# Scan of a coupled oscillator: the square of a guess and a product made from it change their stage on ScalarE and VectorE

## The chip, the cores and the metric

The kernel runs on one core of a Trainium2 chip, as one launch. The metric is the device time of that launch in microseconds. The kernel before took 596.07 us as the median of three runs.

## What is computed

The reference is a small transformer block whose first layer is a recurrence. Only the recurrence matters here. For 8 sequences of 256 units it integrates a FitzHugh-Nagumo system over T = 128 steps of fourth-order Runge-Kutta, with a coupling matrix between the units:

```python
def _derivative(q, p, drive, coupling, bias):
    i_couple = jnp.tanh(q) @ coupling.T
    dq = q - q ** 3 / 3.0 - p + drive + i_couple + bias
    dp = EPSILON * (q + ALPHA - BETA * p)
    return (dq, dp)
```

Each step evaluates this derivative at four states, each made from the one before it: q, q + h/2 dq1, q + h/2 dq2, q + h dq3. Then q and p are advanced with the weights 1, 2, 2, 1 and clipped to [-20, 20]. The 128 values of q are the input of a layer norm, a causal attention, a second small attention and a gated feed-forward layer, which come after the recurrence and do not change here.

## The kernel before, in words

The state of one step is small: 256 units by 8 sequences, held as 128 partitions by 16 columns. The scan is a Python loop over `now` = 1 to 128, written out once for each engine; the engines meet at semaphores that count the steps (`coupled`, `tanh_ready`, `square_ready`, `guess_square_ready`, `cube_hi_ready` and so on). There is no planner: the order of the work on an engine is the order in which its instructions stand in that engine's block, and an engine takes its instructions in that order.

A step has four stages, one for each state. All products with the coupling matrix and all sums are matmuls of TensorE that accumulate into PSUM (`state[0]` to `state[3]`; the addends go through scaled identity matrices, so every sum is a matmul as well). To keep float32 precision with 16-bit matmuls, tanh and the cube are split into a high part, made early from a guess of the state, and a low part, the small rest, made when the true state is there. So a stage s goes round this ring:

- ScalarE: `tanh(s, ...)` reads the state (L536, its row is `psum<-psum`), `squared(s, ...)` squares it (L540).
- VectorE: `low_tanh` subtracts the high part (L781, `th_lo`), `cube_low` makes the low part of the cube (L789, a scan instruction, `cubes`). `cube_low` reads `addend`, into whose third slot `less_cube` of ScalarE has put the negative high part of the cube (L549, `addend<-cube_hi`).
- TensorE: products with `th_lo`, then one matmul with `cubes`, which ends the sum of the next state and raises `coupled[s]`. The next tanh waits for that.

Two guesses are made in a step. `guess23` serves states 2 and 3. `guess41` (L847, row `guess<-factor`) serves state 4 and the first state of the next step. From `guess41` come three things:

- ScalarE: `guess_squared(1, ...)` squares it (L544, `guess_square`).
- VectorE: `cube_high(1, ...)` makes the high part of its cube from that square (L784, `cube_hi`). TensorE adds it to state 4 (L1154), and `less_cube(1)` of ScalarE puts it into `addend` for the scan instruction of the fourth stage.
- ScalarE: its tanh is the high part `hi41` (L602, `hi`), for which TensorE waits ahead of the products of state 4 (L1149).

Other work stands between these instructions. On VectorE: `q_both`, `r3_q`, the sums `p_sum1` to `p_sum3` and `p_guess` of the next p (all of line L776, as one helper records them; the trace drops the numbers of buffers, so `p_sum3` is `p_sum<-psum`), and `both_lo`. On ScalarE: 16-bit copies, `both_hi` (L605), `q_16` (L552) and `p_hi` (L555), and from step 33 on a piece of the weights of the last layer (L619). GpSimd prepares the difference of the drive (`x_step`, L487; `back`, L491), pieces of the drive, and the low parts of the weights (`w_lo`, L475). The DMA queues carry none of what the change touches.

Of the kernel before, what the change touches and what calls it, by code (L numbers as in the profile page):

```python
# [81 lines left out]
def fhn_attention_ffn(nc, x_feat, x_tok, cond_feat, cond_row, coupling_t, bias, wq_t, wk_t, wv_t,  # L82
                      wo, gamma, beta, wq2_t, wk2_t, wv2_e, wo2, w_gate_up_t, w_down_t, out):
    with ExitStack() as ctx:
# [427 lines left out]
        def _(act):  # L512
# [26 lines left out]
            def squared(s, of):  # L539
                nc.scalar.activation((square[:, :], addend[:, 0, :, 0], addend[:, 0, :, 0], addend[:, 1, :, 0])[s], of,  # L540
                                     ACT.Square, scale=(by_cube0, by_cube, by_cube, by_cube3)[s]).then_inc(square_ready[s], 1)

            def guess_squared(i, of):
                nc.scalar.activation(guess_square[:, i, :], of, ACT.Square,  # L544
                                     scale=(by_cube, by_guess)[i]).then_inc(guess_square_ready, 1)

            def less_cube(i, now):
                act.wait_ge(cube_hi_ready[i], now)
                nc.scalar.activation(addend[:, i, :, 2], cube_hi[:, i, :], ACT.Copy, scale=-1.0)  # L549
# [17 lines left out]
            for now in range(1, T + 1):  # L567
                q3 = trace[:, now - 2, :] if now > 1 else q_thrice[:, :]
                piece = now - 1 - (T - SPLIT_STEPS)

                if now > 1:
                    act.wait_ge(coupled[3], now - 1)
                else:
                    act.wait_ge(q0_ready, 3)
                tanh(0, state[3])
                squared(0, state[3])
                if now > 1:
                    act.wait_ge(guess23_ready, now - 1)
                guessed = guess23[:, :] if now > 1 else q0[:, :]
                guess_squared(0, guessed)  # L580
                if now > 1:
                    nc.scalar.activation(hi23[:, :], guessed, ACT.Tanh, scale=down).then_inc(hi23_ready, 1)
                act.wait_ge(p_ready, now)
                nc.scalar.activation(p_kept[:, :], p1[:, :], ACT.Copy, scale=NEXT_P)
                if now > 1:
                    act.wait_ge(clip_ready, now - 1)
                nc.scalar.activation(q_16[:, 0, :], q3, ACT.Copy,
                                     scale=1.0 / (3.0 * SHORT_UNIT)).then_inc(q_16_ready[0], 1)
                less_cube(0, now)

                act.wait_ge(act_ready, now)
                tanh(1, q_act)
                squared(1, q_act)
                act.wait_ge(r2_ready, now)
                short(1, r2_q[:, :])
                act.wait_ge(guess41_ready, now)
                guess_squared(1, guess41[:, :])

                act.wait_ge(coupled[1], now)
                tanh(2, state[1])  # L600
                squared(2, state[1])
                nc.scalar.activation(hi41[:, :], guess41[:, :], ACT.Tanh, scale=down_third).then_inc(hi41_ready, 1)  # L602
                less_cube(1, now)
                act.wait_ge(q_both_ready, now)
                nc.scalar.activation(both_hi[:, :], q_both[:, :], ACT.Copy, scale=1.0 / SHORT_UNIT).then_inc(both_hi_ready, 1)  # L605

                act.wait_ge(coupled[2], now)
                tanh(3, state[2])
                squared(3, state[2])
                act.wait_ge(r3_ready, now)  # L610
                short(2, r3_q[:, :])
                if now < T:
                    act.wait_ge(p_guess_ready, now)
                    high_p(now + 1, p_guess[:, :])
                if piece >= 0:
                    if piece * SPLIT_COLS % PART_COLS == 0:
                        act.wait_ge(ffn_in[piece * SPLIT_COLS // PART_COLS], 16)
                    cols = slice(piece * SPLIT_COLS, (piece + 1) * SPLIT_COLS)
                    nc.scalar.activation(w_hi[:, cols], w_ffn[:, cols], ACT.Copy).then_inc(w_hi_done, 1)  # L619
# [113 lines left out]
        def _(dve):  # L733
# [41 lines left out]
            def axpy(dst, a, scalar, b, op1=ALU.add):  # L775
                return stt(out=dst, in0=a, scalar=scalar, in1=b, op0=ALU.mult, op1=op1)  # L776
# [6 lines left out]
            def cube_high(i, of):  # L783
                stt(out=cube_hi[:, i, :], in0=guess_square[:, i, :], scalar=HALF_H / SHORT_UNIT / (1, 3)[i], in1=of, op0=ALU.subtract,  # L784
                    op1=ALU.mult).then_inc(cube_hi_ready[i], 1)
# [32 lines left out]
            for now in range(1, T + 1):  # L818
                q3 = trace[:, now - 2, :] if now > 1 else q_thrice[:, :]

                low_tanh(0, hi41, now)
                dve.wait_ge(square_ready[0], now)
                nc.vector.tensor_scalar(curve[:, :], square[:, :], (CUBE_LIMIT if now > 1 else NO_LIMIT) / 3.0,  # L823
                                        LINEAR / 3.0, ALU.min, ALU.subtract).then_inc(curve_ready, 1)
                if now > 1:
                    clipped(q3, state[3], LOW, q_high).then_inc(clip_ready, 1)
                dve.wait_ge(guess_square_ready, 2 * now - 1)
                cube_high(0, guess23[:, :] if now > 1 else q0[:, :])
                if now > 1:
                    dve.wait_ge(clip_ready, now - 1)  # L830
                else:
                    dve.wait_ge(curve_ready, 1)
                nc.vector.tensor_tensor(poly[:, :], curve[:, :], q3, ALU.mult).then_inc(poly_ready, 1)  # L833
                dve.wait_ge(poly_ready, now)
                dve.wait_ge(coupled[0], now)
                nc.vector.tensor_tensor(q_act, state[0], poly[:, :], ALU.subtract).then_inc(act_ready, 1)  # L836
                nc.vector.tensor_tensor(q2, state[0], poly[:, :], ALU.subtract).then_inc(q2_ready, 1)  # L837
                dve.wait_ge(q_16_ready[0], now)
                axpy(q_lo[:, :], q3, 1.0 / (3.0 * SHORT_UNIT), q_16[:, 0, :], ALU.subtract).then_inc(q_lo_ready, 1)
                dve.wait_ge(q2_ready, now)  # L840
                axpy(r2_q[:, :], q3, -BACK / 3.0, q2).then_inc(r2_ready, 1)

                low_tanh(1, hi23, now)
                if now == 1:
                    dve.wait_ge(factors_set, 2)
                cube_low(1, factor1[:, :, :], now)
                axpy(guess41[:, :], q2, 6.0, q3, ALU.subtract).then_inc(guess41_ready, 1)  # L847
                axpy(p_sum1[:, :], q3, NEXT_Q[0] / 3.0, p_kept[:, :]).then_inc(booked[0], 1)
                dve.wait_ge(booked[0], 2 * now - 1)
                axpy(p_sum2[:, :], q2, NEXT_Q[1], p_sum1[:, :]).then_inc(booked[0], 1)  # L850
                dve.wait_ge(guess_square_ready, 2 * now)
                cube_high(1, guess41[:, :])

                low_tanh(2, hi23, now)
                cube_low(2, factor2, now)
                axpy(q_both[:, :], state[1], 2.0, q2).then_inc(q_both_ready, 1)
                dve.wait_ge(booked[0], 2 * now)
                axpy(r3_q[:, :], r2_q[:, :], -BACK, state[1]).then_inc(r3_ready, 1)
                axpy(p_sum3[:, :], state[1], NEXT_Q[2], p_sum2[:, :]).then_inc(booked[1], 1)
                if now < T:  # L860
                    dve.wait_ge(booked[1], now)
                    axpy(p_guess[:, :], guess41[:, :], NEXT_Q[3] / 3.0, p_sum3[:, :]).then_inc(p_guess_ready, 1)
                dve.wait_ge(both_hi_ready, now)
                axpy(both_lo[:, :], q_both[:, :], 1.0 / SHORT_UNIT, both_hi[:, :], ALU.subtract).then_inc(both_lo_ready, 1)

                low_tanh(3, hi41, now)
                cube_low(3, factor3, now)
                if now < T:
                    dve.wait_ge(back_ready, 2 * now)
                    axpy(p_next[:, :], state[2], 2.0 * NEXT_Q[3], p_sum3[:, :]).then_inc(p_next_ready, 1)  # L870
                    dve.wait_ge(p_hi_ready, now + 1)
                    axpy(guess23[:, :], state[2], 4.0, back[:, :]).then_inc(guess23_ready, 1)
                    dve.wait_ge(p_next_ready, now)
                    clipped(p1[:, :], p_next[:, :], P_LOW, p_high).then_inc(p_ready, 1)
                    low_p(now + 1)
# [547 lines left out]
```

## Time and profile before

| | us |
|---|---|
| Time before, median of 3 runs | 596.07 |
| lowest and highest of the 3 | 595.36, 598.54 |
| the profiled execution, its own time | 595.3 |
| its span, from the first to the last instruction | 593.5 |
| busy in the span: TensorE matmul | 544.2 (92%) |
| VectorE | 529.4 (89%) |
| ScalarE | 422.7 (71%) |
| GpSimd | 118.9 (20%) |

The durations of the rows include the way of an instruction's result to memory, and the next instruction of the engine starts before that is over. So the busy shares of VectorE and TensorE run up to 9 tenths in every slice of the scan although each of their instructions waits for something of another engine in turn. What tells more is the time from the start of one instruction to the start of the next in the timeline, and which instructions have to be over before the next tanh. In the rows PE is TensorE, DVE VectorE, ACT ScalarE, POOL GpSimd.

### The profile page before, as it was taken

Reading aid. Unit: us, or ns where it says so; the run is one execution under the profiler, and the core shown is the slowest. Engines: PE = TensorE matmul, PEld = TensorE weight load, DVE = VectorE, ACT = ScalarE, POOL = GpSimd, SP = SyncE. Lnnn points to the kernel's source line nnn. Section 1 sums busy time; section 2 is a strip of 40 time slices with the busy share of each in tenths; the row PEclk is TensorE's granted clock in tenths of the full one; section 3 lists DMA queues with packets and bytes.
Section 4 is the critical chain, followed back from the end, with each engine's and each line's share of the span. In section 5 each row is a group of like instructions: output and inputs, shape, how many; then the busy total and the mean of one; then the engine's idle time right before and its main releaser. Section 6 shows DMA issues by size and latency. Waiting matters only on the chain.

```text
span 593.5 us, 34446 instructions
## 1 busy us (share of the span) xinstructions
PE 544.2 (92%) x13399; PEld 490.3 (83%) x13399; DVE 529.4 (89%) x3821; ACT 422.7 (71%) x2785; POOL 118.9 (20%) x446
## 2 busy tenths in 40 slices
PE   3999999999999999999999999999999989998997
PEld 2888888888888888888888888888888875787897
DVE  6999999999999999999999999999999985846675
ACT  3777777777778777777787778777777763445563
POOL 7211121112212221222122212221111140000000
PEclk9999999999999999999999999999999999979999
DMA  5000000000000111100000000000000000000002
GB/s 168 22 23 22 22 22 23 22 22 22 23 23 22 39 39 40 40 4 6 4 4 4 4 4 6 4 4 4 4 4 6 5 2 1 1 0 2 1 1 71
DMA packets 6531, 10.95 MB, mean 18 GB/s; under 512 B 1744, under 2 KB 3040, under 8 KB 6368
## 3 DMA queue, kind: packets, MB, share of 16 engines
q1 hardware_dynamic: 6368, 8.76, 4.9%
q8 instruction: 105, 1.72, 1.2%
q14 instruction: 58, 0.48, 0.3%
HBM read 7.70 MB, written 1.05 MB: 15 GB/s over the span
## 4 chain that ended last, share of the span: by engine, by line
DVE 79%; PE 16%; issue 3%; ACT 1%; DMA 0%; ACTq 0%; DVEq 0%
DVE cubes L789 12%; DVE th_lo L781 10%; DVE p_sum L776 8%; DVE cube_hi L784 5%; DVE guess L776 5%; DVE r_q L776 5%; DVE p L807 4%; DVE psum L836 4%; DVE p_lo L776 4%; DVE p_guess L776 4%; DVE poly L833 3%; DVE trace L807 3%; DVE curve L823 2%; PE psum L1313 2%; PE psum L1314 2%
## 5 line engine op out<-in xcount | busy, mean ns | idle before, releaser
L1069 PE MATMUL psum<-hi,c_lo 128*128 128x8 f16 x2048 | 156.0, 171 | 2.7 <-DVE c_lo L769 2.7
L1069 PE MATMUL psum<-hi,c_hi 128*128 128x8 f16 x2048 | 155.8, 171 | 0.0
L1069 PE MATMUL psum<-th_lo,c_hi 128*128 128x8 f16 x2048 | 133.7, 173 | 0.3
L1069 PEld LDWEIGHTS psum<-hi,c_lo 128*128 128x128 f16 x2048 | 126.1, 106 | 2.8 <-DVE c_lo L769 2.8
L1073 PE MATMUL psum<-resid,km 128*128 128x16 f16 x1024 | 108.8, 183 | 21.0 <-DVE p_lo L776 4.2
L1073 PE MATMUL psum<-q,km 128*128 128x16 f16 x768 | 111.5, 190 | 12.5 <-DVE q_lo L776 0.4
L1069 PEld LDWEIGHTS psum<-hi,c_hi 128*128 128x128 f16 x2048 | 121.5, 104 | 0.0
L536 ACT ACTIVATE psum<-psum 128x16 f32<-128x16 f32 x512 | 85.9, 168 | 47.7 <-PE psum L1073 34.9
L1073 PE MATMUL psum<-p_hi,km 128*128 128x16 f16 x896 | 113.1, 182 | 0.0
L1073 PE MATMUL psum<-p_lo,km 128*128 128x16 f16 x896 | 113.1, 182 | 0.0
L1069 PEld LDWEIGHTS psum<-th_lo,c_hi 128*128 128x128 f16 x2048 | 94.6, 106 | 13.0 <-DVE th_lo L781 0.2
L491 POOL TENSOR_TENSOR back<-x_step,factor 128x16 f32<-128x16 f32 x127 | 28.7, 226 | 359.3 <-DVE factor L837 359.3
L1073 PE MATMUL psum<-cubes,km 128*128 128x16 f16 x512 | 99.3, 194 | 0.0
L1073 PEld LDWEIGHTS psum<-resid,km 128*128 128x128 f16 x1024 | 67.0, 105 | 31.6 <-DVE p_lo L776 27.2
L1073 PE MATMUL psum<-cube_hi,km 128*128 128x16 f16 x512 | 92.6, 181 | 0.0
L781 DVE TENSOR_TENSOR th_lo<-psum,hi 128x16 f16<-128x16 f32 x512 | 88.2, 172 | 0.2 <-ACT psum L536 0.2
L1073 PEld LDWEIGHTS psum<-q,km 128*128 128x128 f16 x768 | 66.9, 104 | 25.5 <-ACT q L552 23.5
L544 ACT ACTIVATE guess_square<-guess 128x16 f32<-128x16 f32 x255 | 55.2, 216 | 29.2 <-DVE guess L776 24.6
L1073 PEld LDWEIGHTS psum<-p_hi,km 128*128 128x128 f16 x896 | 73.9, 104 | 0.0
L540 ACT ACTIVATE addend<-psum 128x16 f32<-128x16 f32 x384 | 73.8, 192 | 0.0
L1073 PEld LDWEIGHTS psum<-p_lo,km 128*128 128x128 f16 x896 | 73.8, 104 | 0.0
L789 DVE TENSOR_TENSOR_SCAN cubes<-psum,addend 128x48 f16<-128x48 f32 x256 | 65.1, 254 | 0.0
(211 smaller groups left out, 1730.6 us busy)
## 6 DMA issues: line engine op xcount, KB each, us to landing
w_ffn<-in_w_gate_up_t SPq DMA_DIRECT2D x8, 256.0 KB, 2.8
w_ffn<-in_w_down_t SPq DMA_DIRECT2D x4, 256.0 KB, 2.8
xt<-in_x_tok SPq DMA_DIRECT2D x4, 256.0 KB, 3.0
hm<-in_cond_row SPq DMA_DIRECT2D x4, 256.0 KB, 3.8
out_y<-xt SPq DMA_DIRECT2D x8, 128.0 KB, 1.7
qtok<-in_x_feat SPq DMA_DIRECT2D x1, 896.0 KB, 4.7
ct<-in_coupling_t SPq DMA_DIRECT2D x1, 256.0 KB, 2.5
wqt<-in_wq_t SPq DMA_DIRECT2D x1, 256.0 KB, 5.1
```

Source lines behind the costliest of these rows:

```text
L491: nc.gpsimd.tensor_tensor(back[:, :], x_step[:, :], q2, ALU.subtract).then_inc(back_ready, 1)
L536: nc.scalar.activation(th, of, ACT.Tanh, scale=(down_third, down, down, down_twice)[s]).then_inc(tanh_ready[s], 1)
L540: nc.scalar.activation((square[:, :], addend[:, 0, :, 0], addend[:, 0, :, 0], addend[:, 1, :, 0])[s], of, ACT.Square, scale=(by_cube0, by_ ...
L544: nc.scalar.activation(guess_square[:, i, :], of, ACT.Square, scale=(by_cube, by_guess)[i]).then_inc(guess_square_ready, 1)
L776: return stt(out=dst, in0=a, scalar=scalar, in1=b, op0=ALU.mult, op1=op1)
L781: nc.vector.tensor_tensor(th_lo[:, s % 2, :], th, hi[:, :], ALU.subtract).then_inc(lo_ready[s], 1)
L784: stt(out=cube_hi[:, i, :], in0=guess_square[:, i, :], scalar=HALF_H / SHORT_UNIT / (1, 3)[i], in1=of, op0=ALU.subtract, op1=ALU.mult).the ...
L789: nc.vector.tensor_tensor_scan(cubes[:, s - 1, :, :].rearrange("p n k -> p (n k)"), factor.rearrange("p n k -> p (n k)"), addend[:, s // 3 ...
L807: return stt(out=dst, in0=raw, scalar=unit[:, low:low + 1], in1=high[:, :], op0=ALU.max, op1=ALU.min)
L836: nc.vector.tensor_tensor(q_act, state[0], poly[:, :], ALU.subtract).then_inc(act_ready, 1)
L1069: return mm(state[s][:, m * B:(m + 1) * B], part[:, k, m * P:(m + 1) * P], moving[:, k * B:(k + 1) * B], start=start, stop=stop)
L1073: return mm(state[s], diag[:, which, :], moving, start=False, stop=stop)
```

## The change

In the second stage, ScalarE no longer waits for `guess41` and no longer squares it, and VectorE no longer makes `cube_hi`. Both are done in the third stage. On ScalarE the order from tanh(2) on is now: tanh, square, the square of the guess, `hi41`, `both_hi`, `less_cube`, and then tanh(3); `less_cube` has changed places with `both_hi`. On VectorE `cube_high` stands behind `p_sum3` and ahead of `p_guess`. The arithmetic is the same, and no instruction is added or removed.

```diff
--- before.py
+++ after.py
@@ -593,16 +593,15 @@
                 squared(1, q_act)
                 act.wait_ge(r2_ready, now)
                 short(1, r2_q[:, :])
-                act.wait_ge(guess41_ready, now)
-                guess_squared(1, guess41[:, :])
-
                 act.wait_ge(coupled[1], now)
                 tanh(2, state[1])
                 squared(2, state[1])
+                act.wait_ge(guess41_ready, now)
+                guess_squared(1, guess41[:, :])
                 nc.scalar.activation(hi41[:, :], guess41[:, :], ACT.Tanh, scale=down_third).then_inc(hi41_ready, 1)
-                less_cube(1, now)
                 act.wait_ge(q_both_ready, now)
                 nc.scalar.activation(both_hi[:, :], q_both[:, :], ACT.Copy, scale=1.0 / SHORT_UNIT).then_inc(both_hi_ready, 1)
+                less_cube(1, now)
 
                 act.wait_ge(coupled[2], now)
                 tanh(3, state[2])
@@ -848,8 +847,6 @@
                 axpy(p_sum1[:, :], q3, NEXT_Q[0] / 3.0, p_kept[:, :]).then_inc(booked[0], 1)
                 dve.wait_ge(booked[0], 2 * now - 1)
                 axpy(p_sum2[:, :], q2, NEXT_Q[1], p_sum1[:, :]).then_inc(booked[0], 1)
-                dve.wait_ge(guess_square_ready, 2 * now)
-                cube_high(1, guess41[:, :])
 
                 low_tanh(2, hi23, now)
                 cube_low(2, factor2, now)
@@ -857,6 +854,8 @@
                 dve.wait_ge(booked[0], 2 * now)
                 axpy(r3_q[:, :], r2_q[:, :], -BACK, state[1]).then_inc(r3_ready, 1)
                 axpy(p_sum3[:, :], state[1], NEXT_Q[2], p_sum2[:, :]).then_inc(booked[1], 1)
+                dve.wait_ge(guess_square_ready, 2 * now)
+                cube_high(1, guess41[:, :])
                 if now < T:
                     dve.wait_ge(booked[1], now)
                     axpy(p_guess[:, :], guess41[:, :], NEXT_Q[3] / 3.0, p_sum3[:, :]).then_inc(p_guess_ready, 1)
```

## Rows read from the trace of the kernel before

**Rows 1.** The page: its head, and the chain that ended last, by engine and line.
```profile
span 593.5 us, 34446 instructions
...
DVE 79%; PE 16%; issue 3%; ACT 1%; DMA 0%; ACTq 0%; DVEq 0%
DVE cubes L789 12%; DVE th_lo L781 10%; DVE p_sum L776 8%; DVE cube_hi L784 5%; DVE guess L776 5%; DVE r_q L776 5%; DVE p L807 4%; DVE psum L836 4%; DVE p_lo L776 4%; DVE p_guess L776 4%; DVE poly L833 3%; DVE trace L807 3%; DVE curve L823 2%; PE psum L1313 2%; PE psum L1314 2%
```

**Rows 2.** Timeline of ScalarE, the first and last of 512 tanh: start, length, instruction.
```profile
10.48 0.16 ACT L536 ACTIVATE psum<-psum 128x16 f32<-128x16 f32 x1
...
480.41 0.17 ACT L536 ACTIVATE psum<-psum 128x16 f32<-128x16 f32 x1
```

**Rows 3.** Timeline of all engines, step 109, from its cube_hi(0) to the next tanh(0).
```profile
408.53 0.16 DVE L784 SCALAR_TENSOR_TENSOR cube_hi<-guess_square,guess 128x16 f16<-128x16 f32 x1
...
408.77 0.21 ACT L549 ACTIVATE addend<-cube_hi 128x16 f32<-128x16 f16 x1
...
409.55 0.25 DVE L776 SCALAR_TENSOR_TENSOR guess<-factor,trace 128x16 f32<-128x16 f32 x1
...
409.69 0.21 PE L1073 MATMUL psum<-cubes,km 128*128 128x16 f16 x1
...
409.72 0.25 POOL L487 TENSOR_TENSOR x_step<-xn 128x16 f32<-128x16 f32 x1
...
409.83 0.22 ACT L544 ACTIVATE guess_square<-guess 128x16 f32<-128x16 f32 x1 [0.25 <-DVE guess L776]
...
409.95 0.17 ACT L536 ACTIVATE psum<-psum 128x16 f32<-128x16 f32 x1
...
410.08 0.18 DVE L784 SCALAR_TENSOR_TENSOR cube_hi<-guess_square,guess 128x16 f16<-128x16 f32 x1
...
410.08 0.22 ACT L602 ACTIVATE hi<-guess 128x16 f16<-128x16 f32 x1
...
410.17 0.17 DVE L781 TENSOR_TENSOR th_lo<-psum,hi 128x16 f16<-128x16 f32 x1
...
410.26 0.26 DVE L789 TENSOR_TENSOR_SCAN cubes<-psum,addend 128x48 f16<-128x48 f32 x1
...
410.29 0.22 ACT L549 ACTIVATE addend<-cube_hi 128x16 f32<-128x16 f16 x1
...
410.43 0.15 DVE L776 SCALAR_TENSOR_TENSOR q_both<-psum,factor 128x16 f32<-128x16 f32 x1
410.50 0.16 DVE L776 SCALAR_TENSOR_TENSOR r_q<-r_q,psum 128x16 f32<-128x16 f32 x1
...
410.57 0.21 PE L1073 MATMUL psum<-cubes,km 128*128 128x16 f16 x1
410.57 0.17 DVE L776 SCALAR_TENSOR_TENSOR p_sum<-psum,p_sum 128x16 f32<-128x16 f32 x1
...
410.61 0.22 ACT L605 ACTIVATE both_hi<-q_both 128x16 f16<-128x16 f32 x1
...
410.78 0.17 DVE L776 SCALAR_TENSOR_TENSOR p_guess<-guess,p_sum 128x16 f32<-128x16 f32 x1
...
410.82 0.17 ACT L536 ACTIVATE psum<-psum 128x16 f32<-128x16 f32 x1
...
410.96 0.17 PE L1073 MATMUL psum<-cube_hi,km 128*128 128x16 f16 x1
411.02 0.17 DVE L781 TENSOR_TENSOR th_lo<-psum,hi 128x16 f16<-128x16 f32 x1
...
411.66 0.17 ACT L536 ACTIVATE psum<-psum 128x16 f32<-128x16 f32 x1 [0.24 <-PE psum L1073]
```

**Rows 4.** Timeline of all engines, step 67, a cube_hi beside a GpSimd instruction.
```profile
255.11 0.32 POOL L475 TENSOR_TENSOR w_lo<-w_ffn,w_hi 128x64 fp32r<-128x64 f32 x1
...
255.21 0.25 DVE L784 SCALAR_TENSOR_TENSOR cube_hi<-guess_square,guess 128x16 f16<-128x16 f32 x1
...
255.50 0.23 ACT L549 ACTIVATE addend<-cube_hi 128x16 f32<-128x16 f16 x1
```

## The prediction

> **What bounds the kernel now.** I read the page's chain first, then the timeline. The profiled execution took 595.3 us around a span of 593.5 us, so 1.8 us lie outside, and the median of the runs shown is 0.8 us more. The chain gives VectorE 79% of the span and a cube_hi line of its own 5% [rows 1]. That invites the thought that a VectorE instruction taken out of a stage shortens it. The timeline says something narrower. The 512 tanh of the scan run from 10.48 to 480.41 us [rows 2], four to each of 128 steps, and the time between neighbouring tanh is the length of a stage. Subtracting all of them gives means over the steps: from tanh(1) to tanh(2), the second stage, 0.888 us; from tanh(2) to tanh(3), the third, 0.873 us; from tanh(3) to the next tanh(0) 0.846 us. The second takes 0.85 to 0.87 us in 59 steps, 0.88 or 0.89 in 51 and more in the rest; the third 0.86 or 0.87 us in 107.
>
> Step 109 shows what a stage is made of [rows 3]. In the third, tanh(2) starts at 409.95, th_lo at 410.17, the scan instruction that makes cubes at 410.26, TensorE's last matmul (of cubes) at 410.57, tanh(3) at 410.82. The fourth has the same ring: tanh 410.82, th_lo 411.02, next tanh 411.66. What stands beside this ring costs nothing until a ring instruction has to queue behind it. So the question is what stands in front of th_lo and tanh in the engines' queues, before and after.
>
> **What is removed from the second stage.** On ScalarE, guess_square leaves the place in front of tanh(2). In step 109 it starts at 409.83, when guess41 (409.55, 0.25 long) has landed, and tanh(2) follows 0.12 us behind, 0.26 us after the cubes matmul of 409.69 [rows 3]. Where ScalarE is free, the shortest such distance in the 128 steps is 0.24 us, and the mean time from tanh(1) to that matmul is 0.621 us. The second stage then comes to 0.861 us instead of 0.888: 128 x 0.027 = **3.5 us won**.
>
> On VectorE, cube_hi leaves the place in front of th_lo. It starts at 410.08 and th_lo at 410.17, 0.22 us after tanh(2); in the fourth stage, with nothing in front, the distance is 0.20 [rows 3]. So 0.02 us of the third stage is released, and more in some ten steps where cube_hi is stretched to 0.25 us beside a GpSimd instruction [rows 4]. This changes the third stage only if the rest of it still ends at the cubes matmul.
>
> **What is added to the third stage, ScalarE.** The new order is tanh(2), square, guess_square, hi, both_hi, less_cube, tanh(3). guess_square has its input long before tanh(2), so it runs at once. It pushes hi (now at 410.08, 0.13 after tanh(2), 0.22 long) back by about 0.12 us, so it lands at 0.47, and TensorE asks for it only behind the cubes matmul, 0.62 after tanh(2) [rows 3]. Cost nothing; without that cover it would be 0.12 us. both_hi waits for q_both as before.
>
> **What is added to the third stage, VectorE.** All times are from tanh(2). th_lo 0.20, the scan 0.09 later, q_both 0.17, r_q 0.07 and p_sum3 0.07 after that [rows 3]: p_sum3 starts at 0.60. cube_hi now stands behind it. Its wait for guess_square (started at about 0.13, 0.22 long) is over by 0.4, so only the spacing of two VectorE instructions counts. Nearest rows: 0.07 from r_q to p_sum3; the far end is 0.21, the distance from p_sum3 to p_guess, which needs p_sum3's result [rows 3]. cube_hi needs nothing of p_sum3's, so I take 0.07: it starts at **0.67**. It sits in the hole that p_guess leaves anyway: p_guess could start at 0.81, and cube_hi holds VectorE to about 0.76 (0.09 from cube_hi to th_lo in the row). Cost nothing on VectorE; if the hole were not there, both_lo and p_guess would be some 0.1 us later, still in front of a tanh(3) that is late already.
>
> The price is on ScalarE. less_cube needs cube_hi, and it is queued **in front of** tanh(3). From cube_hi to less_cube the rows give 0.21 (410.08 to 410.29), 0.24 (408.53 to 408.77) and 0.29 with the stretched one; the shortest way from any VectorE instruction to ScalarE beside them is 0.18 (q_both to both_hi) [rows 3, 4]. I take 0.21: less_cube starts at 0.88. Behind it comes tanh(3), 0.12 later as tanh(2) behind guess_square: **1.00 us**, where cubes would have allowed 0.85. Behind tanh(3) on ScalarE stand its square and the two conversions of that stage, and on the other engines th_lo, the last scan and the matmuls of the fourth state wait for it, so the whole fourth stage moves. That stage cannot give the time back: tanh(3) to th_lo to scan to matmul to tanh(0) is its whole length. TensorE's cube_hi product stands at 410.96, 1.01 after tanh(2) [rows 3]; cube_hi lands at 0.85, so that wait adds nothing.
>
> **The sum.** Third stage: 128 x (1.00 - 0.873) = 16.3 us lost. Second: 3.5 won. Net 12.8 us slower: 608.1 beside the profiled 595.3, and **608.9 us** beside the median 596.07, 2.1% more. With both unknown distances short (0.06 and 0.18) tanh(3) comes at 0.96: 11.1 - 3.5 gives 603.7. With cube_hi held to 0.21 behind p_sum3 it comes at 1.14: 34.2 - 3.5 gives 626.8.
>
> One page would put cube_hi later. The rows show r_q and p_sum3, both of which read the PSUM state, 0.07 us apart [rows 3]. The Trainium skill (Perfetto Trace Analysis, Optimizing Scalar/DVE Operations) charges a VectorE instruction about 125 ns of engine time when it reads PSUM, about 60 when it reads SBUF; this trace disagrees, as 0.07 fits the smaller figure. By the page the sum would be about 616 us (rival C).
>
> **Rivals.**
> A, faster: cube_hi and less_cube both fit beside the ring, and only the two releases are left, 3.5 us and 128 x (0.873 - 0.855) = 2.3 us: 590.3 us. For it: VectorE has the hole, ScalarE is idle between both_hi and tanh(3). Against: less_cube must start 0.12 before 0.85, so cube_hi would have to start by 0.52 after tanh(2), before even r_q has started (0.53). Chance 0.07. Between (cube_hi at 0.55 to 0.59, tanh(3) at 0.88 to 0.92) loss and win cancel to within 0.5%: chance 0.05.
> B, slower by more: GpSimd stretches cube_hi in its new place as it does in the old one. The row has cube_hi 0.25 long, starting 0.10 after a GpSimd instruction, and less_cube 0.29 behind it [rows 4]; tanh(3) would come at 1.08, and the sum is 26.5 - 3.5, or 619.1 us. Decided by whether GpSimd works between 0.67 and 0.85 after tanh(2). Against: its last instruction of step 109 starts at 409.72 and ends 0.02 after tanh(2) [rows 3]. Chance 0.10. The Trainium skill (SBUF — State Buffer, Who interferes with whom) says that a VectorE instruction with two SBUF inputs contends with a GpSimd instruction that reads SBUF; the stretched row agrees.
> C, slower by some more: p_sum3, with its PSUM operand, holds VectorE longer than r_q did, and cube_hi starts 0.055 us later, between my 0.07 and the far row's 0.21: 7 us more, 615.9 us. The 0.07 of the row speaks against it. Chance 0.10.
>
> **How the numbers follow.** The forecast has 0.68. 0.5% (3 us) is about what a measurement of this kernel can tell from no change. Slower by more: 0.68 + 0.10 + 0.10 = 0.88; the same 0.05; faster 0.07. The range runs from 603, the short distances, to 620, which takes in B and C; outside are A, the cancelling cases and a cube_hi held up to p_guess's place.
>
> **What would show it.** In the profile after: tanh(2) to tanh(3) about 1.00 us, tanh(1) to tanh(2) 0.86, the other two stages as now; cube_hi 0.67 after tanh(2) and 0.17 long; ScalarE idle some 0.1 us in front of less_cube in every step, put down to cube_hi; guess_square no longer waiting for guess41. Wrong if tanh(3) starts 0.25 after the cubes matmul as before, if cube_hi starts before 0.55 or after 0.75, or if the fourth stage gets shorter.

## The result, and the profile after

The changed kernel takes 612.76 us (median of four runs) against 595.72 us for the kernel before: the ratio is 1.0308, 95% interval 1.0272 to 1.0343. It is slower, by 17.0 us where 12.8 us were forecast.

The page of the changed kernel, its head and the chain that ended last, which answer to [rows 1]:

```profile
span 610.8 us, 34446 instructions
...
PE 44%; DVE 40%; ACT 11%; issue 4%; DMA 0%; ACTq 0%; DVEq 0%
PE psum L1072 15%; PE psum L1068 15%; DVE cubes L788 8%; DVE th_lo L780 8%; ACT psum L536 5%; ACT addend L549 5%; DVE p L806 4%; DVE p_lo L775 4%; DVE p_sum L775 2%; DVE guess L775 2%; DVE cube_hi L783 2%; DVE r_q L775 2%; PE psum L1312 2%; PE psum L1313 2%; PE psum L1314 2%
```

The count of instructions is the same, the span 17.3 us longer. ScalarE has come into the chain with 11% (1% before), half of it tanh and half `addend` (L549), the instruction of `less_cube`. That TensorE's part of this chain went from 16% to 44% is not the price: in the fastest kernel below it is 46%.

The timeline of step 109, which answers to [rows 3] (start, length, instruction; VectorE and TensorE lines have moved up by one):

```profile
425.51 0.21 PE L1072 MATMUL psum<-cubes,km 128*128 128x16 f16 x1
...
425.75 0.17 ACT L536 ACTIVATE psum<-psum 128x16 f32<-128x16 f32 x1 [0.35 <-PE psum L1072]
...
425.83 0.19 ACT L540 ACTIVATE addend<-psum 128x16 f32<-128x16 f32 x1
...
425.90 0.22 ACT L544 ACTIVATE guess_square<-guess 128x16 f32<-128x16 f32 x1
...
425.95 0.17 DVE L780 TENSOR_TENSOR th_lo<-psum,hi 128x16 f16<-128x16 f32 x1
...
426.00 0.22 ACT L601 ACTIVATE hi<-guess 128x16 f16<-128x16 f32 x1
...
426.05 0.26 DVE L788 TENSOR_TENSOR_SCAN cubes<-psum,addend 128x48 f16<-128x48 f32 x1
...
426.23 0.15 DVE L775 SCALAR_TENSOR_TENSOR q_both<-psum,factor 128x16 f32<-128x16 f32 x1
...
426.29 0.16 DVE L775 SCALAR_TENSOR_TENSOR r_q<-r_q,psum 128x16 f32<-128x16 f32 x1
...
426.37 0.21 PE L1072 MATMUL psum<-cubes,km 128*128 128x16 f16 x1
426.37 0.17 DVE L775 SCALAR_TENSOR_TENSOR p_sum<-psum,p_sum 128x16 f32<-128x16 f32 x1
...
426.41 0.22 ACT L603 ACTIVATE both_hi<-q_both 128x16 f16<-128x16 f32 x1 [0.19 <-DVE q_both L775]
...
426.45 0.16 DVE L783 SCALAR_TENSOR_TENSOR cube_hi<-guess_square,guess 128x16 f16<-128x16 f32 x1
...
426.57 0.18 DVE L775 SCALAR_TENSOR_TENSOR p_guess<-guess,p_sum 128x16 f32<-128x16 f32 x1
...
426.65 0.22 ACT L549 ACTIVATE addend<-cube_hi 128x16 f32<-128x16 f16 x1
...
426.77 0.17 ACT L536 ACTIVATE psum<-psum 128x16 f32<-128x16 f32 x1
426.84 0.22 ACT L540 ACTIVATE addend<-psum 128x16 f32<-128x16 f32 x1
...
426.98 0.17 DVE L780 TENSOR_TENSOR th_lo<-psum,hi 128x16 f16<-128x16 f32 x1
...
427.09 0.26 DVE L788 TENSOR_TENSOR_SCAN cubes<-psum,addend 128x48 f16<-128x48 f32 x1
...
427.64 0.17 ACT L536 ACTIVATE psum<-psum 128x16 f32<-128x16 f32 x1 [0.27 <-PE psum L1072]
```

From tanh(2) at 425.75 on: th_lo 0.20 later, the scan instruction 0.30, the cubes matmul 0.62. So the fourth state's ring could have gone on at 426.62, 0.25 behind that matmul, as in the kernel before (matmul 410.57, tanh 410.82 in [rows 3]). But tanh(3) starts at 426.77. On ScalarE both_hi starts at 426.41, and the next instruction is less_cube at 426.65: it had to wait for cube_hi, which VectorE started at 426.45, 0.70 after tanh(2), right behind p_sum (p_sum3, at 426.37). tanh(3) follows 0.12 behind less_cube.

The mean lengths of the four stages, each from the subtraction of all 128 steps' tanh rows (us):

| from | tanh(0) | tanh(1) | tanh(2) | tanh(3) | 
|---|---|---|---|---|
| to | tanh(1) | tanh(2) | tanh(3) | next tanh(0) |
| before | 1.071 | 0.888 | 0.873 | 0.846 |
| changed | 1.069 | 0.867 | 1.023 | 0.863 |
| 128 x the difference | -0.3 | -2.7 | +19.2 | +2.2 |

The sum is 18.4 us over the scan. What comes after the last tanh took 113.1 us before and 111.5 us now, although the change does not touch it. In the scan the granted TensorE clock is 1.00 in both profiles, the upper of its two levels; in the stretch behind it, part of which runs at the lower level, its mean is 0.95 before and 0.98 now. The profiles of the other twelve kernels go the same way: with 0.95 this stretch takes 113.1 to 113.7 us, with 0.97 112.7 to 113.1, with 0.98 110.6 to 111.5. So those 1.6 us are no effect of the change.

One view would have misled. The group of less_cube on ScalarE (busy, mean ns, idle time before it and what ended it):

```profile
L549 ACT ACTIVATE addend<-cube_hi 128x16 f32<-128x16 f16 x256 | 55.1, 215 | 4.1 <-DVE cube_hi L783 0.4
```

Only 4.1 us of idle time stand before 256 of these, and 0.4 of it is put down to cube_hi. The length of both_hi's row, 0.22 us, reaches almost up to less_cube's start, so the engine counts as busy while nothing could be issued. The wait is seen from start to start: 0.24 us from both_hi to less_cube, where the same two instructions stand 0.12 apart when cube_hi is there long before (in the kernel below in which only these two are swapped). The wait is therefore about 0.12 us in every step.

### The profile page after: what moved, and what is told of

Its sections match the earlier page's. It is cut to its first block, busy times and chain, and to the rows that moved or that the text cites. A ratio compares the mean times of both kernels' runs of the same rounds, so it can differ in the third digit from the quotient of the medians.

```text
span 610.8 us, 34446 instructions
## 1 busy us (share of the span) xinstructions
PE 542.2 (89%) x13399; PEld 489.0 (80%) x13399; DVE 525.3 (86%) x3821; ACT 408.0 (67%) x2785; POOL 118.7 (19%) x446
## 4 chain that ended last, share of the span: by engine, by line
PE 44%; DVE 40%; ACT 11%; issue 4%; DMA 0%; ACTq 0%; DVEq 0%
PE psum L1072 15%; PE psum L1068 15%; DVE cubes L788 8%; DVE th_lo L780 8%; ACT psum L536 5%; ACT addend L549 5%; DVE p L806 4%; DVE p_lo L775 4%; DVE p_sum L775 2%; DVE guess L775 2%; DVE cube_hi L783 2%; DVE r_q L775 2%; PE psum L1312 2%; PE psum L1313 2%; PE psum L1314 2%
## 5 line engine op out<-in xcount | busy, mean ns | idle before, releaser
L1072 PE MATMUL psum<-cubes,km 128*128 128x16 f16 x512 | 100.7, 197 | 0.0
L540 ACT ACTIVATE addend<-psum 128x16 f32<-128x16 f32 x384 | 76.5, 199 | 0.0
L788 DVE TENSOR_TENSOR_SCAN cubes<-psum,addend 128x48 f16<-128x48 f32 x256 | 65.7, 257 | 0.0
L552 ACT ACTIVATE q<-r_q 128x16 f16<-128x16 f32 x256 | 55.3, 216 | 3.9 <-DVE r_q L775 0.7
```

Source lines behind the costliest of these rows:

```text
L552: nc.scalar.activation(q_16[:, s, :], of, ACT.Copy, scale=1.0 / SHORT_UNIT).then_inc(q_16_ready[s], 1)
L788: nc.vector.tensor_tensor_scan(cubes[:, s - 1, :, :].rearrange("p n k -> p (n k)"), factor.rearrange("p n k -> p (n k)"), addend[:, s // 3 ...
L1072: return mm(state[s], diag[:, which, :], moving, start=False, stop=stop)
```

## The experiments

Twelve kernels ran, each beside runs of the kernel before (594.3 to 595.8 us). The queue theory is the prediction's: tanh(3) is late because it stands behind less_cube in ScalarE's queue, and less_cube waits for cube_hi. Its rivals say that VectorE's new order or TensorE's sum is what holds the stage. The table has their times and the mean lengths of the stages in their profiles (us); the first stage, from tanh(0) to tanh(1), is 1.07 us in all of them.

| kernel | us | ratio to before, 95% interval | tanh(1)-(2) | (2)-(3) | (3)-(0) |
|---|---|---|---|---|---|
| less_cube on GpSimd | 604.5 | 1.0169 (1.0144 to 1.0195) | 0.870 | 0.867 | 0.942 |
| less_cube on VectorE | 601.0 | 1.0111 (1.0086 to 1.0137) | 0.867 | 0.866 | 0.918 |
| VectorE's half alone | 617.7 | 1.0401 (1.0373 to 1.0429) | 0.888 | 1.032 | 0.861 |
| cube_hi later | 640.7 | one run | 0.867 | 1.233 | 0.861 |
| cube_hi earlier | 605.3 | 1.0193 (1.0151 to 1.0234) | 0.867 | 0.969 | 0.858 |
| cube_hi and less_cube earlier | 593.7 | 0.9989 (0.9965 to 1.0013) | 0.868 | 0.889 | 0.852 |
| before, only the two copies swapped | 600.3 | 1.0090 (1.0055 to 1.0124) | 0.888 | 0.895 | 0.861 |
| ScalarE's half alone | 622.6 | one run | 0.865 | 1.120 | 0.846 |
| GpSimd, cube_hi earlier | 601.4 | 1.0112 (1.0085 to 1.0139) | 0.870 | 0.867 | 0.929 |
| VectorE, cube_hi earlier | 601.8 | 1.0118 (1.0085 to 1.0151) | 0.867 | 0.870 | 0.924 |
| the same with one wait | 593.1 | 0.9953 (0.9935 to 0.9972) | 0.871 | 0.868 | 0.853 |
| before, with a second wait | 605.6 | 1.0164 (1.0140 to 1.0187) | 0.891 | 0.878 | 0.920 |

**less_cube off ScalarE, on GpSimd.**

```diff
-                less_cube(1, now)
...
+                pool.wait_ge(cube_hi_ready[1], now)
+                nc.gpsimd.tensor_scalar(addend[:, 1, :, 2], cube_hi[:, 1, :], -1.0, None, ALU.mult).then_inc(less_ready, 1)
...
                 low_tanh(3, hi41, now)
+                dve.wait_ge(less_ready, now)
                 cube_low(3, factor3, now)
```

> The changed kernel with less_cube(1) taken off ScalarE and given to GpSimd; VectorE's order stays as changed, with one more wait in front of its last scan instruction. Queue theory (tanh(3) is late because it is queued on ScalarE behind less_cube, which waits for cube_hi): tanh(3) comes 0.86 us after tanh(2) instead of 1.02, the fourth stage goes back to 0.846, in all 128 x (0.163 + 0.017) = 23 us less than the changed kernel's 612.8: 589.5 us, about 1% under the kernel before. VectorE rival (cube_hi in its new place pushes the low parts back): 613 us, the third stage still 1.02. TensorE rival (the fourth state's sum waits for cube_hi or hi): 613 us as well.

**less_cube off ScalarE, on VectorE behind both_lo.**

```diff
-                less_cube(1, now)
...
+                dve.wait_ge(cube_hi_ready[1], now)
+                nc.vector.tensor_scalar(addend[:, 1, :, 2], cube_hi[:, 1, :], -1.0, None, ALU.mult).then_inc(less_ready, 1)
                 low_tanh(3, hi41, now)
+                dve.wait_ge(less_ready, now)
                 cube_low(3, factor3, now)
```

> The changed kernel with less_cube(1) taken off ScalarE and made by VectorE itself, behind both_lo, where VectorE waits for tanh(3). Queue theory: the instruction starts at about 1.00 us after tanh(2) and th_lo of the fourth stage at 1.06, so it just fits: 589.5 us, at most 3 us more if it does not quite. VectorE rival: one more instruction on VectorE in the stage, 613 us or more.

In both, the third stage is 0.867 us, as the queue theory says and neither rival does: VectorE's cube_hi stands where the change put it, TensorE's work is the same, and 20 us of the loss are gone. But the totals missed by 15 and 12 us, because the fourth stage grew to 0.942 and 0.918. The GpSimd run, timeline of step 109:

```profile
418.67 0.16 DVE L789 SCALAR_TENSOR_TENSOR cube_hi<-guess_square,guess 128x16 f16<-128x16 f32 x1
...
418.83 0.17 ACT L543 ACTIVATE psum<-psum 128x16 f32<-128x16 f32 x1
...
418.91 0.19 ACT L547 ACTIVATE addend<-psum 128x16 f32<-128x16 f32 x1
418.92 0.26 POOL L481 TENSOR_SCALAR addend<-cube_hi 128x16 f32<-128x16 f16 x1 [1.13 <-DVE cube_hi L789]
...
419.03 0.17 DVE L786 TENSOR_TENSOR th_lo<-psum,hi 128x16 f16<-128x16 f32 x1
...
419.22 0.26 DVE L794 TENSOR_TENSOR_SCAN cubes<-psum,addend 128x48 f16<-128x48 f32 x1
```

The scan instruction at 419.22 starts 0.19 behind th_lo instead of 0.10. GpSimd's product started 0.09 us after cube_hi had ended (418.83) and ended at 419.18. That would explain this kernel, not the VectorE one, and is taken up below.

**One half of the change without the other.** VectorE's half, with less_cube behind both_hi (against the changed kernel):

```diff
+                act.wait_ge(guess41_ready, now)
+                guess_squared(1, guess41[:, :])
                 act.wait_ge(coupled[1], now)
                 tanh(2, state[1])
                 squared(2, state[1])
-                act.wait_ge(guess41_ready, now)
-                guess_squared(1, guess41[:, :])
```

> The changed kernel with guess_square put back into the second stage: VectorE's half of the change and the new place of less_cube alone. Queue theory: the second stage is 0.888 us again instead of 0.867 (2.7 us more), the third stays at 1.02: 615.5 us. If the move of guess_square were the cause of the loss: about 596 us.

ScalarE's half, from the kernel before:

```diff
-                act.wait_ge(guess41_ready, now)
-                guess_squared(1, guess41[:, :])
                 act.wait_ge(coupled[1], now)
                 tanh(2, state[1])
                 squared(2, state[1])
+                act.wait_ge(guess41_ready, now)
+                guess_squared(1, guess41[:, :])
```

> The kernel before with ScalarE's half alone: guess_square behind the square of the third stage, cube_hi still ahead of th_lo on VectorE. Queue theory, on the other queue: cube_hi waits for guess_square until 0.40 us after tanh(2), th_lo stands behind it and starts at 0.49 instead of 0.22, tanh(3) at 1.15: 35 us lost, 3.5 won in the second stage, 627 us.

VectorE's half with less_cube's new place carries the whole loss of the third stage, and the second stage is back at 0.888. The total, 617.7 us, is 2 us above the forecast, as the third stage came to 1.032 and not 1.02. ScalarE's half alone makes the same kind of loss in the other queue; its timeline:

```profile
434.23 0.17 ACT L536 ACTIVATE psum<-psum 128x16 f32<-128x16 f32 x1 [0.35 <-PE psum L1072]
...
434.37 0.22 ACT L544 ACTIVATE guess_square<-guess 128x16 f32<-128x16 f32 x1
...
434.62 0.17 DVE L783 SCALAR_TENSOR_TENSOR cube_hi<-guess_square,guess 128x16 f16<-128x16 f32 x1 [0.24 <-ACT guess_square L544]
...
434.71 0.17 DVE L780 TENSOR_TENSOR th_lo<-psum,hi 128x16 f16<-128x16 f32 x1
...
435.35 0.17 ACT L536 ACTIVATE psum<-psum 128x16 f32<-128x16 f32 x1
```

cube_hi waits for guess_square until 0.39 after tanh(2), and th_lo stands behind it at 0.48. The forecast 627 us was 4 us too high, as tanh(3) came at 1.12 and not at 1.15.

**cube_hi one place later, and earlier.** Later:

```diff
-                dve.wait_ge(guess_square_ready, 2 * now)
-                cube_high(1, guess41[:, :])
...
                 axpy(p_guess[:, :], guess41[:, :], NEXT_Q[3] / 3.0, p_sum3[:, :]).then_inc(p_guess_ready, 1)
+                dve.wait_ge(guess_square_ready, 2 * now)
+                cube_high(1, guess41[:, :])
```

> The changed kernel with cube_hi one place later on VectorE, behind p_guess. Queue theory: cube_hi starts at 0.91 us after tanh(2) instead of 0.69, less_cube at 1.12, tanh(3) at 1.24: the third stage grows by the whole 0.22 us, 128 x 0.22 = 28 us, 640 us. VectorE rival (only the number of instructions in the stage counts): 613 us.

Earlier (the same two lines, from behind p_sum3 to directly behind `cube_low(2, factor2, now)`):

> The changed kernel with cube_hi earlier on VectorE, directly behind the scan instruction of the third stage and ahead of q_both; ScalarE's order as changed. Queue theory: cube_hi at 0.47 us after tanh(2), q_both 0.10 later than now, both_hi at 0.76, less_cube right behind it at 0.87, tanh(3) at 0.99 instead of 1.02: 4 us less, 608.6 us. VectorE rival (more work ahead of the sums): 613 us or more.

The third stage follows cube_hi one for one when it goes later (a single run): 0.21 us more, 27 us, as the queue theory said, while the number of instructions on VectorE is the same. When it goes earlier, both_hi, which also stands in front of tanh(3), becomes the limit: 0.969 us, and 605.3 us where 608.6 were expected.

**cube_hi earlier, and less_cube ahead of both_hi** (against the run just above).

```diff
+                less_cube(1, now)
                 act.wait_ge(q_both_ready, now)
                 nc.scalar.activation(both_hi[:, :], q_both[:, :], ACT.Copy, scale=1.0 / SHORT_UNIT).then_inc(both_hi_ready, 1)
-                less_cube(1, now)
```

> As the run with cube_hi directly behind the scan instruction, and less_cube ahead of both_hi on ScalarE. Queue theory: less_cube at 0.68 us after tanh(2), both_hi at 0.79, tanh(3) close behind it at 0.91: 14 us less than the changed kernel, 598 us. For the 0.017 us of the fourth stage: if a square that comes close behind a tanh that itself stands close behind another instruction is the cause, the fourth stage is still 0.86; if it is TensorE starting again after a longer wait for the q copy, it is 0.85, as that wait is shorter here.

```profile
410.80 0.15 DVE L783 SCALAR_TENSOR_TENSOR cube_hi<-guess_square,guess 128x16 f16<-128x16 f32 x1
...
410.98 0.22 ACT L549 ACTIVATE addend<-cube_hi 128x16 f32<-128x16 f16 x1 [0.19 <-DVE cube_hi L783]
...
411.11 0.20 ACT L604 ACTIVATE both_hi<-q_both 128x16 f16<-128x16 f32 x1
...
411.21 0.16 ACT L536 ACTIVATE psum<-psum 128x16 f32<-128x16 f32 x1
```

tanh(3) comes 0.10 behind both_hi and 0.89 after tanh(2); the total is 593.7 us, no different from before. So the change with another order of the same instructions costs nothing: what was lost lay in the order alone. The forecast, 598 us, was 4 us too high: tanh(3) came at 0.89 and not at 0.91, and the fourth stage is 0.852 and not 0.86. That is the length which the expectation named for TensorE's longer wait, a question taken up below.

**Only the swap of less_cube and both_hi, in the kernel before.**

```diff
-                less_cube(1, now)
                 act.wait_ge(q_both_ready, now)
                 nc.scalar.activation(both_hi[:, :], q_both[:, :], ACT.Copy, scale=1.0 / SHORT_UNIT).then_inc(both_hi_ready, 1)
+                less_cube(1, now)
```

> The kernel before with one part of the change alone: less_cube behind both_hi instead of ahead of it. Queue theory: less_cube needs nothing late here but takes ScalarE's time behind both_hi: 0.67 + 0.11 = 0.78 us after tanh(2), tanh(3) at 0.90 instead of 0.873: 3 us, and 2 us for the fourth stage if the close-behind square is its cause: 600.5 us. If ScalarE had room there: 595.7 us.

600.3 us, as expected. This part of the change costs by itself: nothing waits here, there is just one more instruction between both_hi and tanh(3).

**Why the fourth stage is longer in the changed kernel.** In the kernel before, the square behind tanh(3) is 0.19 us long and starts 0.080 behind it (step 109, the square and the scan instruction):

```profile
410.90 0.19 ACT L540 ACTIVATE addend<-psum 128x16 f32<-128x16 f32 x1
...
411.12 0.26 DVE L789 TENSOR_TENSOR_SCAN cubes<-psum,addend 128x48 f16<-128x48 f32 x1
```

Where less_cube stands directly in front of tanh(3) (the changed kernel, its variants with cube_hi later and earlier, VectorE's half, the swap) the square starts 0.063 behind and is 0.22 long; with both_hi close in front, 0.20 to 0.21. In all of these the scan instruction starts 0.03 after the square's end: in the changed kernel 0.315 instead of 0.301 after tanh(3). From the scan instruction to tanh(0) it is 0.545 to 0.547 us in every one of the fourteen kernels, so the later scan instruction accounts for all of the stage's growth but 0.001 or 0.002 us. TensorE's longer wait for the q copy does not decide it. In front of that product TensorE is idle 0.10 us a step in the swap, as in the kernel before, 0.24 in the changed kernel and 0.30 with cube_hi later, and the fourth stage is 0.861 to 0.863 in all but the kernel before, which has 0.846.

**What held the scan instruction when less_cube was off ScalarE.** First both were given time, by cube_hi directly behind the scan instruction; on VectorE less_cube moved up behind p_sum3 as well:

```diff
                 cube_low(2, factor2, now)
+                dve.wait_ge(guess_square_ready, 2 * now)
+                cube_high(1, guess41[:, :])
...
-                dve.wait_ge(guess_square_ready, 2 * now)
-                cube_high(1, guess41[:, :])
```

> less_cube(1) on GpSimd, and cube_hi directly behind the scan instruction of the third stage on VectorE (0.47 us after tanh(2)). If the fourth stage of the first GpSimd run was long only because GpSimd finished 0.09 us too late for the scan instruction: GpSimd now starts at 0.73 and ends at 0.99 us after tanh(2), the scan instruction wants it at 1.16, so the fourth stage goes back to 0.85, with the third at 0.865 and the second at 0.867: 128 x (3.650 - 3.678) = 3.6 us under the kernel before, 591 us. If GpSimd disturbs VectorE's neighbouring instructions: above 594.6 us.

> less_cube(1) on VectorE in the gap behind p_sum3, with cube_hi directly behind the scan instruction of the third stage. If the fourth stage of the first VectorE run was long only because the scan instruction waited for less_cube made 0.08 us in front of it: less_cube now starts at 0.78 us after tanh(2) and is over at 0.98, both_lo at 1.00 and th_lo at 1.07 still fit, the fourth stage is 0.85: 591 us as well. If the stage has no room for one more VectorE instruction: th_lo of the fourth stage later than 0.21 after tanh(3), and above 594.6 us.

Both missed: the fourth stage stayed at 0.929 and 0.924. On VectorE, step 109:

```profile
417.28 0.17 DVE L860 TENSOR_SCALAR addend<-cube_hi 128x16 f32<-128x16 f16 x1
...
417.36 0.17 ACT L537 ACTIVATE psum<-psum 128x16 f32<-128x16 f32 x1
...
417.44 0.20 ACT L541 ACTIVATE addend<-psum 128x16 f32<-128x16 f32 x1
...
417.58 0.17 DVE L780 TENSOR_TENSOR th_lo<-psum,hi 128x16 f16<-128x16 f32 x1
...
417.74 0.26 DVE L788 TENSOR_TENSOR_SCAN cubes<-psum,addend 128x48 f16<-128x48 f32 x1
```

less_cube is over at 417.45, the square at 417.64, th_lo leaves room at 417.68 (0.10 behind its start, as in the kernel before), and still the scan instruction starts at 417.74, 0.10 after the square. It was 0.10 in the two VectorE kernels and in the GpSimd one with cube_hi early, 0.12 in the first GpSimd one, and 0.03 in all others so far. What the four share is the second wait in front of that instruction. (In the GpSimd one there is a second effect, below.) Two kernels test the wait by itself. One takes it away from the VectorE kernel:

```diff
-                nc.vector.tensor_scalar(...).then_inc(less_ready, 1)
+                nc.vector.tensor_scalar(...).then_inc(square_ready[3], 1)
...
-                dve.wait_ge(less_ready, now)
-                cube_low(3, factor3, now)
+                cube_low(3, factor3, 2 * now)
```

> As the run with less_cube on VectorE in the gap behind p_sum3, but less_cube counts up the same semaphore as the square of the fourth stage, so that the scan instruction waits once, for twice the count, instead of twice. In the four runs with a second wait that instruction started 0.10 us after the square's end, in all others 0.03. If the second wait is what costs 0.07 us a step: the distance is 0.03 again, the fourth stage 0.865 instead of 0.924, 7.5 us less than that run: 594 us. If the cost is less_cube itself, or reading what it has just written: still 601.8 us.

The other adds one to the kernel before:

```diff
                 low_tanh(3, hi41, now)
+                dve.wait_ge(both_hi_ready, now)
                 cube_low(3, factor3, now)
```

> The kernel before with one thing added: a second wait in front of the last scan instruction of a step, on a semaphore (both_hi_ready) that VectorE has already waited for two instructions earlier. If a second wait costs VectorE 0.07 us even when it is fulfilled: the fourth stage 0.916 instead of 0.846, 128 x 0.07 = 9 us, 604.5 us. If only waits that are still open cost: 595.5 us.

With one wait, step 109 (its page counts 34446 instructions, as before):

```profile
409.26 0.17 ACT L536 ACTIVATE psum<-psum 128x16 f32<-128x16 f32 x1
...
409.33 0.20 ACT L540 ACTIVATE addend<-psum 128x16 f32<-128x16 f32 x1
...
409.48 0.17 DVE L779 TENSOR_TENSOR th_lo<-psum,hi 128x16 f16<-128x16 f32 x1
...
409.56 0.26 DVE L787 TENSOR_TENSOR_SCAN cubes<-psum,addend 128x48 f16<-128x48 f32 x1
```

With the second wait in the kernel before:

```profile
span 604.5 us, 34574 instructions
```

```profile
419.91 0.17 ACT L536 ACTIVATE psum<-psum 128x16 f32<-128x16 f32 x1
...
419.99 0.19 ACT L540 ACTIVATE addend<-psum 128x16 f32<-128x16 f32 x1
...
420.11 0.17 DVE L781 TENSOR_TENSOR th_lo<-psum,hi 128x16 f16<-128x16 f32 x1
...
420.28 0.26 DVE L789 TENSOR_TENSOR_SCAN cubes<-psum,addend 128x48 f16<-128x48 f32 x1
```

The square ends at 409.53 and 420.18; the scan instruction starts 0.03 and 0.10 later. The count of instructions of the second is 128 above the kernel before's, one for each step. The trace has them in VectorE's queue, at L788, the line of the wait for the square. First the kernel before, then the one with the second wait (count; shortest, median and longest ns; first and last start):

```profile
L788 DVEq EVENT_SEMAPHORE  x1: 21/21/21, 12.4 to 12.4; - x1
```

```profile
L788 DVEq EVENT_SEMAPHORE  x129: 21/21/21, 12.5 to 491.2; - x129
```

In step 109 this instruction starts at 420.21, 0.04 after the square's end and about where the scan instruction would have started; the scan instruction follows 0.07 behind it. In all five kernels with a second wait it starts 0.04 after the square's end in the mean. So the second wait is an instruction of its own, it takes over the wait that is still open, and it cost 0.07 us a step, 10 us in all, although the added semaphore had long been reached. The Trainium skill (Perfetto Trace Analysis, Identifying Dependency Chains) says that an instruction which waits on several engines may get event-semaphore instructions put in front of it; the trace agrees, and here two semaphores that one engine, ScalarE, raises were enough.

The kernel with less_cube on VectorE and one wait is the only one that beats both: 593.1 us, 0.5% under the kernel before (0.9953, 0.9935 to 0.9972) and some 20 us under the changed one; in the profiles its scan, from the first tanh to the last, takes 467.7 us against 469.9. It keeps the 2 us that the change wins in the second stage, and has one instruction fewer on ScalarE and one more on VectorE.

## Why the prediction was right, and where it was off

- **The second stage** was released as said: guess_square no longer waits or stands in front of tanh(2). 2.7 us instead of 3.5, as the stage came to 0.867 and not 0.861: the prediction put the shortest distance from the cubes matmul to tanh(2), 0.24, in the place of a mean, which is 0.246 now.
- **hi and cube_hi cost nothing where they stand**: hi runs 0.25 after tanh(2), TensorE does not wait for it, and p_guess starts at 0.82, as forecast within 0.01. cube_hi sits in the hole in front of it.
- **cube_hi's start** was worked out as 0.67 and is 0.70 in the mean. The spacing behind p_sum was 0.08, close to the 0.07 taken; the other 0.02 came before it, as p_sum started at 0.62 and not 0.60. The prediction let th_lo's earlier start carry the scan instruction and all behind it along in full (0.29); it starts at 0.30, 0.03 after the end of the square that it reads (425.83, 0.19 long).
- **less_cube and tanh(3)** follow it by 0.20 and 0.12 us, against 0.21 and 0.12. The term of the third stage was mechanically right and mis-sized: 16.3 us worked out, 19.2 measured, as tanh(3) came at 1.02 and not at 1.00: cube_hi 0.03 late, less_cube 0.01 closer behind it. Without less_cube in the way tanh(3) came at 0.867, where the prediction had 0.85 for the ring.
- **The fourth stage** is the step that failed. The prediction called it a fixed length, which cannot give time back; it did not ask whether it could get longer. It did, by 0.017 us or 2.2 us in all, because ScalarE's square comes later to its end when tanh and square are issued close behind less_cube; the swap by itself gives 0.861 already. Over the scan the loss is 18.4 us where 12.8 were forecast: 2.9 us more in the third stage, 2.2 in the fourth, 0.8 less won in the second, and 0.3 won in the first.
- **The sign to look for** was partly wrong: idle time in front of less_cube did not appear (4.1 us in all), for the reason given with its row.
- **Rival A** fell with the start of cube_hi. **Rival B** did not occur: cube_hi is 0.16 long in the new place. That GpSimd can disturb VectorE there is seen in the run with GpSimd and an early cube_hi:

```profile
417.27 0.24 POOL L492 TENSOR_TENSOR x_step<-xn 128x16 f32<-128x16 f32 x1
...
417.34 0.20 DVE L781 SCALAR_TENSOR_TENSOR both_lo<-q_both,both_hi 128x16 f16<-128x16 f32 x1
...
417.46 0.16 DVE L786 TENSOR_TENSOR th_lo<-psum,hi 128x16 f16<-128x16 f32 x1
```

both_lo, issued 0.07 behind a GpSimd instruction, is 0.20 long and not 0.17, and th_lo starts 0.25 after tanh(3), against 0.22 in the VectorE run with an early cube_hi. The Trainium skill's rule on two SBUF inputs (SBUF — State Buffer, Who interferes with whom) agrees, as both_lo reads q_both and both_hi from SBUF. In the first GpSimd run, where GpSimd's instruction starts 0.04 behind both_lo, both_lo keeps its 0.17.
- **Rival C** fell: p_sum, which reads PSUM, is followed by cube_hi after 0.08 us, where the rival needed about 0.125. The Trainium skill's figure (Perfetto Trace Analysis, Optimizing Scalar/DVE Operations) of about 125 ns for a VectorE instruction that reads PSUM does not fit this trace.

## What to carry to other kernels

When work moves out of one stage of a ring into the next, do not ask only whether its engine has room: list what stands behind each moved instruction in its queue, and find the one that belongs to the ring. A small copy that waits for another engine, queued in front of the ring's next instruction, costs its whole lateness in every turn. And put a new dependency on a wait that the instruction has already, by counting up the same semaphore, rather than giving it a second one.

## What the runs showed of the hardware

- A second wait in front of a VectorE instruction cost 0.07 us even when its semaphore had long been reached, and shows as one more instruction, 0.02 us long, in the engine's queue; waiting once for the doubled count of a shared semaphore did not.
- A square of ScalarE was 0.19 us long with room in front of its tanh, 0.20 to 0.21 when tanh starts 0.11 to 0.12 behind both_hi, and 0.22 when it starts as close behind less_cube. Why less_cube weighs more than both_hi was not settled; less_cube writes every third element, both_hi a dense row, and that was not tried.
- GpSimd started 0.09 us after the end of the VectorE instruction that it waited for, ScalarE 0.04 (426.61 to 426.65).
